# Attention over a history: the last group in parts of 8 and 5 steps, groups 2 and 6 in six loads, products between the scores

## The chip, the cores and the metric

One Trainium2 chip, all 8 of its cores, each with its own share of the batch and no exchange between them. The metric is the device time of the slowest core in microseconds.

## What is computed

For each of 2048 targets (width 128) there is a history of 200 rows of 128 floats and a mask. Attention with 4 heads of 32:

```python
q = target_item @ W_q.T
k = history_sequence @ W_k.T
v = history_sequence @ W_v.T
scores = einsum('bhd,bhld->bhl', q, k) / sqrt(32)
scores = where(mask != 0, scores, -inf)
out = einsum('bhl,bhld->bhd', softmax(scores), v)
return out.reshape(B, 128) @ W_o.T
```

All of it is float32. The history is 210 MB, 26 MB of it for each core, and is by far the largest thing that is read.

## The kernel before

**Algebra.** k and v are never formed. W_q and W_k are multiplied into one matrix, and each target gives for each head a vector u; the score of a history row is its product with u. The context of a head is the weighted sum of raw history rows, and W_v and W_o are folded into one matrix, outW, applied once at the end.

**Groups and steps.** A core has 256 targets, in 8 groups of 32. A group's history lies in a buffer x (four buffers, group g in x[g % 4]) as 128 partitions by 12 full steps of 512 columns and a last one of 256, T = 13 steps in all. LOADS names the DMAs of a group by their steps: (0,4), (4,8), (8,13) in most groups, four loads in groups 2 and 6, seven in the last. Units 0 to 6 are the whole groups; the last group is two units, A1 (steps 0 to 6) and B1 (6 to 13), each with its own maximum and exponential, joined at the end by factors (joint_factors, ctx_part).

**The stages of a unit.**
1. SP (the DMA queue) issues the loads in order, one DMA each. From group 4 on it first waits until the weighted products of the group four before it are done (ctx_ready), as that frees the buffer.
2. VectorE transposes each load in 32x32 blocks (transpose_rows, L296) into xT.
3. TensorE makes the scores, `scores(u, piece)`: a product that puts the mask in (L524, only in piece 0), then for the steps of the piece 32 matmuls (L535), and for the last half step 16 (L543). A piece waits until the transpositions of its loads are done. `pieces(u)` cuts a unit in two: at the start of the group's final load, which is step 8 in most groups and step 10 in groups 2 and 6.
4. VectorE takes the maximum over the unit (take_max, L300). ScalarE makes the exponential with its sum (exponential, L407). VectorE transposes the probabilities (transpose_probs, L309) and takes the reciprocal of the sum (L312).
5. ScalarE and GpSimd, for B1 VectorE too, spread them by small copies into the block-diagonal weights (copy_weights, L208): ScalarE has nine copies, or six for B1.
6. TensorE makes the weighted sums of history rows, `weighted(u, half)`: L570 for the full steps, L577 for the last one. A half of a whole group is steps 0 to 6 or 6 to 13.
7. ScalarE normalises the context (normalize_ctx, L427), TensorE transposes it (transpose_ctx, L591), ScalarE copies it to ctxT (copy_ctxT, L432).
8. `project(n)` multiplies ctxT by outW (L598), project(0) for groups 0 to 3 and project(1) for 4 to 7, in four products of which the profile shows two matmuls each; ScalarE copies the result (copy_y, L438) and SP stores it.

**Order.** Every engine's order is written by hand. On TensorE groups 0 to 6 run in a loop of two turns of four groups, of which the second turn has three: scores of a group, then the weighted products of the group before it, with a context's transposition between its halves. After the loop come the two units of the last group. VectorE's order in a group is: first load, maximum of the group before, second load, probabilities of the group before, the other loads. On all engines an instruction that waits holds up what is queued behind it. These are TensorE's last calls:

```python
scores(A1, 0)
weighted(WHOLE - 1, 0)
transpose_ctx(WHOLE - 2)
scores(B1, 0)
scores(B1, 1)
weighted(WHOLE - 1, 1)
weighted(A1, 0)
transpose_ctx(WHOLE - 1)
weighted(B1, 0)
project(0, range(0, 2))
transpose_ctx(LAST)
project(0, range(2, H))
project(1, range(H))
```

Of the kernel before, what the change touches and what calls it, by code (L numbers as in the profile page):

```python
# [15 lines left out]
T = FULL + 1  # L16
# [4 lines left out]
LOOPED = 4  # L21
# [5 lines left out]
FINE_LOADS = [(0, 4), (4, 8), (8, 10), (10, T)]  # L27
# [7 lines left out]
def target_attention(nc, consts, hist, mask, y):  # L35
# [11 lines left out]
    H = D // HD  # L47
# [7 lines left out]
    WHOLE = GROUPS - 1  # L55
    LAST = GROUPS - 1
    UNITS = [(g, 0, T) for g in range(WHOLE)] + [(LAST, 0, 6), (LAST, 6, T)]
# [3 lines left out]
    def pieces(u):  # L61
        final = LOADS[u][-1][0] if u < WHOLE else None
        return [(0, final), (final, T)] if u < WHOLE else [(0, 6)] if u == A1 else [(6, 11), (11, T)]
# [25 lines left out]
    with ctx:  # L89
# [197 lines left out]
        def _(dve):  # L287
# [10 lines left out]
            def take_max(u):  # L298
                dve.wait_ge(scores_ready, u + 1)
                nc.vector.reduce_max(negmax[:, u:u + 1], ps_scores[u % 2][:, score_columns(u).start:S + 1], AX.X,  # L300
                                     negate=True).then_inc(negmax_ready, 1)
# [52 lines left out]
            transpose_rows(0, 0)  # L354
            nc.vector.memset(weights[0][:], 0.0).then_inc(weights_zeroed, 1)  # L355
            transpose_u(0)
            transpose_rows(0, 1)
# [3 lines left out]
            transpose_rows(0, 2)  # L361
            for u in range(1, WHOLE):
                transpose_rows(u, 0)
                take_max(u - 1)
                if u == LOOPED:
                    dve.wait_ge(masked_later_ready, 1)
                    nc.vector.tensor_copy(masked[:], masked_later[:]).then_inc(masked_ready, 1)
                transpose_rows(u, 1)
                transpose_probs(u - 1)
                for i in range(2, len(LOADS[u])):  # L370
                    transpose_rows(u, i)
            transpose_rows(A1, 0)
            take_max(WHOLE - 1)
            transpose_rows(A1, 1)
            transpose_probs(WHOLE - 1)
            transpose_rows(A1, 2)
            transpose_rows(B1, 3)
# [22 lines left out]
        def _(act):  # L400
# [85 lines left out]
            exponential(A1)  # L486
            copy_ctxT(WHOLE - 2)
# [12 lines left out]
            copy_y(0)  # L500
# [4 lines left out]
        def _(pe):  # L505
# [87 lines left out]
            def project(n, heads):  # L593
                g0, g1 = PROJECTED[n]
                rows = GROUP * (g1 - g0)
                pe.wait_ge(ctxT_copied, g1 - 1)
                for h in heads:
                    last = nc.tensor.matmul(y_bank[n][0:rows, 0:D], ctxT[:, h, GROUP * g0:GROUP * g1], outW[:, h, :],  # L598
                                            start=(h == 0), stop=(h == H - 1))
                if h == H - 1:  # L600
                    last.then_inc(y_ready, 1)
# [36 lines left out]
            with pe.Fori(0, 2):  # L638
                for u in range(LOOPED - 1):
                    scores(u, 0)  # L640
                    scores(u, 1)
                    if u == 0:
                        with pe.If_ne(turn, 0):
                            weighted(LOOPED - 1, 0)
                            transpose_ctx(LOOPED - 2)
                            weighted(LOOPED - 1, 1)
                    else:
                        weighted(u - 1, 0)
                        if u == 1:
                            with pe.If_ne(turn, 0):  # L650
                                transpose_ctx(LOOPED - 1)
                        else:
                            transpose_ctx(u - 2)
                        weighted(u - 1, 1)
# [14 lines left out]
            scores(A1, 0)  # L669
            weighted(WHOLE - 1, 0)  # L670
# [7 lines left out]
            project(0, range(0, 2))  # L678
            transpose_ctx(LAST)
            project(0, range(2, H))  # L680
            project(1, range(H))
# [37 lines left out]
```

## Time and profile before

| | us |
|---|---|
| median of 3 runs | 105.34 |
| lowest, highest | 105.17, 106.0 |
| the profiled execution, its own time | 105.18 |
| its slowest core, first to last instruction (core 7) | 103.6 |
| its fastest core (core 5) | 101.3 |
| core 7 busy: TensorE, VectorE, ScalarE, GpSimd | 75.7, 74.1, 45.1, 26.2 |
| core 7: share of the span in which the chain that ended last lay on DMA, on TensorE | 41%, 27% |

The span runs from the first to the last instruction of a core; the time of the execution is a little longer. The profile gives the granted clock of TensorE, 1.00 for 2.4 GHz and 0.50 for 1.2 GHz. Busy times of an engine are over the whole span and say little of the end, where the loads are over.

### The profile page before, as it was taken

What the parts mean: (1) busy time and instruction counts of PE and PEld (TensorE: products, weight loads), DVE (VectorE), ACT (ScalarE), POOL (GpSimd) and SP (SyncE); (2) the same over time, 40 slices, a digit from 0 to 9 for tenths busy, and PEclk for the clock granted to TensorE, in tenths of its full rate; (3) what the DMA queues carried; (4) which work ended last, traced back from release to release, by engine and by line L of the source; (5) the groups of instructions that cost most, each with busy time, mean ns of one, the idle gap of its engine ahead of it and who ended that gap; (6) DMA issues with size and microseconds to landing.
All of it is one profiled execution on the core that took longest, in us unless ns stands there. A gap on an engine that the chain in (4) does not pass through costs nothing.

```text
span 103.6 us, 3778 instructions; the slowest of 8 cores (101.3 to 103.6 us)
## 1 busy us (share of the span) xinstructions
PE 75.7 (73%) x1534; PEld 51.5 (50%) x1534; DVE 74.1 (72%) x82; ACT 45.1 (44%) x161; POOL 26.2 (25%) x82
## 2 busy tenths in 40 slices
PE   0159455850299948980999869999919999899791
PEld 0133120440047825840478638738705786697670
DVE  3803897898796992999625998997999099937210
ACT  2240159702580277029602194283237028588321
POOL 5600998000520070007000160070033007143000
PEclk9999976997559999998558999999997599999999
DMA  0969999999999999999999999999999960000001
GB/s 5 315 190 332 292 328 335 310 331 354 346 353 316 342 344 350 337 306 358 352 318 317 361 311 342 319 339 314 348 317 348 344 220 14 6 0 6 6 0 51
DMA packets 4909, 27.13 MB, mean 262 GB/s; under 512 B 544, under 2 KB 928, under 8 KB 2464
## 3 DMA queue, kind: packets, MB, share of 16 engines
q1 hardware_dynamic: 4896, 26.95, 78.6%
q8 instruction: 9, 0.15, 0.6%
q14 instruction: 4, 0.03, 0.1%
HBM read 26.81 MB, written 0.13 MB: 260 GB/s over the span
## 4 chain that ended last, share of the span: by engine, by line
DMA 41%; PE 27%; issue 11%; DVE 9%; ACT 7%; SPq 2%; ACTq 0%; DVEq 0%
DMA x<-hist 41%; PE ps_scores L535 14%; PE ps_ctx L570 6%; DVE xT L296 4%; ACT weights L208 3%; PE ps_scores L543 3%; ACT keys L447 2%; DVE probsT L309 2%; DVE weights L355 1%; SPq L231 1%; PE ps_y L598 1%; PE ps_ctx L598 1%; PE ps_trans L591 1%; DVE negmax L300 1%; ACT outW L470 1%
## 5 line engine op out<-in xcount | busy, mean ns | idle before, releaser
L296 DVE STREAM_TRANSPOSE xT<-x 128x2048 f32<-128x2048 f32 (+5 forms) x30 | 57.7, 1939 | 10.6 <-DMA x<-hist 10.4
L535 PE MATMUL ps_scores<-xT,keys 128*32 128x128 f32 (+6 forms) x544 | 29.1, 368 | 7.5 <-DVE xT L296 4.4
L208 POOL COPY weights<-probsT 32x104 f32<-32x104 f32 (+2 forms) x60 | 15.6, 260 | 62.0 <-DVE probsT L309 53.6
L208 ACT COPY weights<-probsT 32x104 f32<-32x104 f32 (+2 forms) x78 | 20.8, 267 | 15.5 <-DVE probsT L309 12.7
L535 PEld LDWEIGHTS ps_scores<-xT,keys 128*32 128x32 f32 x544 | 17.8, 125 | 18.4 <-issue 14.8
L570 PE MATMUL ps_ctx<-x,weights 128*32 128x128 f32 x768 | 24.3, 274 | 0.5 <-ACT weights L208 0.4
L570 PEld LDWEIGHTS ps_ctx<-x,weights 128*32 128x32 f32 x768 | 20.1, 110 | 2.0 <-issue 1.1
L407 ACT ACTIVATE probs<-ps_scores,negmax 128x416 f32<-128x416 f32 (+2 forms) x9 | 5.1, 569 | 24.3 <-DVE negmax L300 24.3
L300 DVE TENSOR_REDUCE negmax<-ps_scores 128x1 f32<-128x417 f32 (+2 forms) x9 | 4.7, 527 | 8.8 <-PE ps_scores L543 8.8
L524 PE MATMUL ps_scores<-masked,picks 128*128 128x416 bf16 (+2 forms) x9 | 3.1, 343 | 8.3 <-issue 8.3
L524 PEld LDWEIGHTS ps_scores<-masked,picks 128*128 128x128 bf16 x9 | 0.9, 103 | 10.4 <-issue 10.4
L447 ACT COPY keys<-x 32x128 f32<-32x128 f32 x16 | 4.8, 300 | 2.9 <-DVE x L320 2.7
L543 PE MATMUL ps_scores<-xT,keys 128*64 128x32 f32 x128 | 5.7, 236 | 0.0
L543 PEld LDWEIGHTS ps_scores<-xT,keys 128*64 128x64 f32 x128 | 4.9, 151 | 1.5 <-issue 1.3
L309 DVE STREAM_TRANSPOSE probsT<-probs 128x416 f32<-128x416 f32 (+2 forms) x9 | 4.8, 530 | 0.7 <-ACT probs L407 0.7
L447 ACT COPY keys<-uT 32x128 f32<-32x128 f32 x16 | 4.8, 301 | 0.2
L509 PE MATMUL ps_y<-zeros 128*128 128x512 bf16 x6 | 2.7, 623 | 2.1 <-DVE x L320 2.1
L606 PE MATMUL ps_trans<-ident,x 128*128 128x128 f32 x2 | 0.7, 434 | 4.8 <-DMA x<-consts 4.8
L432 ACT COPY ctxT<-ps_trans 128x128 f32<-128x128 f32 x8 | 2.1, 261 | 3.9 <-PE ps_trans L591 3.9
L577 PE MATMUL ps_ctx<-x,weights 128*64 128x128 f32 x32 | 3.5, 298 | 0.0
L214 POOL TENSOR_SCALAR masked<-mask_in,wrong_half 128x192 bf16<-128x192 int32 x2 | 1.9, 926 | 5.8 <-DMA mask_in<-mask 5.8
L591 PE MATMUL ps_trans<-ident,ctx_rows 128*128 128x128 f32 x8 | 2.5, 318 | 0.8 <-ACT ctx_rows L427 0.6
(61 smaller groups left out, 44.4 us busy)
## 6 DMA issues: line engine op xcount, KB each, us to landing
x<-hist SPq DMA_DIRECT2D x14, 1024.0 KB, 16.7
x<-hist SPq DMA_DIRECT2D x5, 1152.0 KB, 20.3
x<-hist SPq DMA_DIRECT2D x7, 512.0 KB, 13.4
x<-hist SPq DMA_DIRECT2D x2, 640.0 KB, 22.9
x<-consts SPq DMA_DIRECT2D x1, 384.0 KB, 3.6
x<-hist SPq DMA_DIRECT2D x1, 384.0 KB, 15.3
x<-hist SPq DMA_DIRECT2D x1, 256.0 KB, 14.8
mask_in<-mask SPq DMA_DIRECT2D x1, 200.0 KB, 7.9
```

The lines of the kernel that those rows point to most:

```text
L208: last = engine_copy(weights[g % 2][QUAD * a:QUAD * (a + 1), t0:t1, tile, a, :], probsT[g % 2][QUAD * tile:QUAD * (tile + 1), t0:t1, a, :])
L296: nc.vector.transpose(xT[g % 2][:, c0:c1], x[k][:, c0:c1]).then_inc(xT_ready, 1)
L300: nc.vector.reduce_max(negmax[:, u:u + 1], ps_scores[u % 2][:, score_columns(u).start:S + 1], AX.X, negate=True).then_inc(negmax_ready, 1)
L309: nc.vector.transpose(probsT[g % 2][:, t0:t1].rearrange("p t a m -> p (t a m)"), probs[g % 2][:, t0:t1].rearrange("p t j -> p (t j)")).the ...
L407: nc.scalar.activation(probs[g % 2][:, t0:t1].rearrange("p t j -> p (t j)"), ps_scores[u % 2][:, score_columns(u)], ACT.Exp, bias=negmax[: ...
L447: last = nc.scalar.copy(keys[rows, :, n0:n0 + TILES, a].rearrange("p b n h i -> p b h n i"), uT[c][rows].rearrange("p (b h n i) -> p b h n ...
L524: nc.tensor.matmul(ps_scores[u % 2][:, cols], picks[:, n0:n0 + TILES].rearrange("p n a h b -> p (n a h b)"), masked[:, t0:t1].rearrange("p ...
L535: last = nc.tensor.matmul(ps_scores[u % 2][QUAD * tile:QUAD * (tile + 1), first:first + (full - s0) * QUAD], keys[:, b, n0 + tile].rearran ...
L543: last = nc.tensor.matmul(ps_scores[u % 2][64 * pair:64 * (pair + 1), S - QUAD:S], keys[:, b, n0 + 2 * pair:n0 + 2 * pair + 2].rearrange(" ...
L570: op = nc.tensor.matmul(ctx_bank(u)[QUAD * tile:QUAD * (tile + 1), :], held[:, t, tile].rearrange("p a m -> p (a m)"), x[g % XBUFS][:, at: ...
L577: op = nc.tensor.matmul(ctx_bank(u)[64 * pair:64 * (pair + 1), :], held[:, FULL, 2 * pair:2 * pair + 2].rearrange("p s a m -> p (s a m)"), ...
L591: nc.tensor.transpose(ps_trans[:, 0:P], ctx_rows[g % 2][:], ident[:]).then_inc(ctxT_ready, 1)
```

## The change

The last group is cut at step 8 and not at step 6. Groups 2 and 6 come in six loads, and all whole groups have their score pieces cut at step 8. In groups 2 and 6 TensorE makes the first half of the older group's weighted products between the two pieces. VectorE's order is rewritten by the loads' steps: loads that begin before step 4 come ahead of the maximum; in the last group (2,4) is now ahead of the maximum of unit 6. project(0) is one block behind scores(A1, 0), and its copy stands behind A1's exponential on ScalarE.

```diff
--- before.py
+++ after.py
@@ -24,7 +24,7 @@
 
 
 WHOLE_LOADS = [(0, 4), (4, 8), (8, T)]
-FINE_LOADS = [(0, 4), (4, 8), (8, 10), (10, T)]
+FINE_LOADS = [(0, 2), (2, 4), (4, 6), (6, 8), (8, 10), (10, T)]
 LOADS = [FINE_LOADS if g % LOOPED == 2 else WHOLE_LOADS for g in range(7)] + [[(0, 2), (2, 4), (4, 6), (6, 8), (8, 10), (10, 11), (11, T)]]
 
 
@@ -54,13 +54,12 @@
 
     WHOLE = GROUPS - 1
     LAST = GROUPS - 1
-    UNITS = [(g, 0, T) for g in range(WHOLE)] + [(LAST, 0, 6), (LAST, 6, T)]
+    UNITS = [(g, 0, T) for g in range(WHOLE)] + [(LAST, 0, 8), (LAST, 8, T)]
     NU = len(UNITS)
     A1, B1 = range(NU - 2, NU)
 
     def pieces(u):
-        final = LOADS[u][-1][0] if u < WHOLE else None
-        return [(0, final), (final, T)] if u < WHOLE else [(0, 6)] if u == A1 else [(6, 11), (11, T)]
+        return [(0, 8), (8, T)] if u < WHOLE else [(0, 8)] if u == A1 else [(8, 11), (11, T)]
 
     def halves(u):
         return [(0, 6), (6, T)] if u < WHOLE else [UNITS[u][1:]]
@@ -351,30 +350,37 @@
             dve.wait_ge(halves_ready, 6)
             nc.vector.tensor_scalar(wrong_end[:], right_end[:], 0.0, None, ALU.is_equal).then_inc(wrong_ready, 1)
             set_floor(0)
-            transpose_rows(0, 0)
+            rows0 = [[i for i, (t0, _) in enumerate(LOADS[0]) if t0 // 4 == n] for n in range(2)]
+            for i in rows0[0]:
+                transpose_rows(0, i)
             nc.vector.memset(weights[0][:], 0.0).then_inc(weights_zeroed, 1)
             transpose_u(0)
-            transpose_rows(0, 1)
+            for i in rows0[1]:
+                transpose_rows(0, i)
             transpose_u(1)
             dve.wait_ge(uT_ready, 2)
             set_floor(1)
-            transpose_rows(0, 2)
+            for i in range(rows0[1][-1] + 1, len(LOADS[0])):
+                transpose_rows(0, i)
             for u in range(1, WHOLE):
-                transpose_rows(u, 0)
+                early = [i for i, (t0, _) in enumerate(LOADS[u]) if t0 < 4]
+                later = [i for i, (t0, _) in enumerate(LOADS[u]) if t0 >= 4]
+                for i in early:
+                    transpose_rows(u, i)
                 take_max(u - 1)
                 if u == LOOPED:
                     dve.wait_ge(masked_later_ready, 1)
                     nc.vector.tensor_copy(masked[:], masked_later[:]).then_inc(masked_ready, 1)
-                transpose_rows(u, 1)
+                transpose_rows(u, later[0])
                 transpose_probs(u - 1)
-                for i in range(2, len(LOADS[u])):
+                for i in later[1:]:
                     transpose_rows(u, i)
             transpose_rows(A1, 0)
+            transpose_rows(A1, 1)
             take_max(WHOLE - 1)
-            transpose_rows(A1, 1)
+            transpose_rows(A1, 2)
             transpose_probs(WHOLE - 1)
-            transpose_rows(A1, 2)
-            transpose_rows(B1, 3)
+            transpose_rows(A1, 3)
             transpose_rows(B1, 4)
             take_max(A1)
             transpose_rows(B1, 5)
@@ -484,6 +490,7 @@
                 if u + LOOPED < GROUPS:
                     place_keys(u + LOOPED)
             exponential(A1)
+            copy_y(0)
             copy_ctxT(WHOLE - 2)
             spread_weights(A1)
             exponential(B1)
@@ -497,7 +504,6 @@
             act.wait_ge(factor_ready, 1)
             nc.scalar.activation(ctx_part[:], ctx_bank(A1), ACT.Copy, scale=factor[:, 0:1]).then_inc(part_scaled, 1)
             copy_ctxT(LAST)
-            copy_y(0)
             copy_y(1)
 
 
@@ -590,15 +596,14 @@
                 pe.wait_ge(ctxT_copied, g + 3 if g < 2 else g - 1)
                 nc.tensor.transpose(ps_trans[:, 0:P], ctx_rows[g % 2][:], ident[:]).then_inc(ctxT_ready, 1)
 
-            def project(n, heads):
+            def project(n):
                 g0, g1 = PROJECTED[n]
                 rows = GROUP * (g1 - g0)
                 pe.wait_ge(ctxT_copied, g1 - 1)
-                for h in heads:
+                for h in range(H):
                     last = nc.tensor.matmul(y_bank[n][0:rows, 0:D], ctxT[:, h, GROUP * g0:GROUP * g1], outW[:, h, :],
                                             start=(h == 0), stop=(h == H - 1))
-                if h == H - 1:
-                    last.then_inc(y_ready, 1)
+                last.then_inc(y_ready, 1)
 
             pe.wait_ge(ident_ready, 1)
             pe.wait_ge(const_loaded, 16)
@@ -638,19 +643,21 @@
             with pe.Fori(0, 2):
                 for u in range(LOOPED - 1):
                     scores(u, 0)
+                    if u == 2:
+                        weighted(u - 1, 0)
                     scores(u, 1)
                     if u == 0:
                         with pe.If_ne(turn, 0):
                             weighted(LOOPED - 1, 0)
                             transpose_ctx(LOOPED - 2)
                             weighted(LOOPED - 1, 1)
-                    else:
+                    if u == 1:
                         weighted(u - 1, 0)
-                        if u == 1:
-                            with pe.If_ne(turn, 0):
-                                transpose_ctx(LOOPED - 1)
-                        else:
-                            transpose_ctx(u - 2)
+                        with pe.If_ne(turn, 0):
+                            transpose_ctx(LOOPED - 1)
+                        weighted(u - 1, 1)
+                    if u == 2:
+                        transpose_ctx(u - 2)
                         weighted(u - 1, 1)
                 with pe.If_eq(turn, 0):
                     scores(LOOPED - 1, 0)
@@ -667,6 +674,7 @@
                     pe.sem_inc(ctxT_copied, -LOOPED)
                 pe.reg_alu(turn, turn, 1, ALU.add)
             scores(A1, 0)
+            project(0)
             weighted(WHOLE - 1, 0)
             transpose_ctx(WHOLE - 2)
             scores(B1, 0)
@@ -675,10 +683,8 @@
             weighted(A1, 0)
             transpose_ctx(WHOLE - 1)
             weighted(B1, 0)
-            project(0, range(0, 2))
             transpose_ctx(LAST)
-            project(0, range(2, H))
-            project(1, range(H))
+            project(1)
 
 
 NCORES = 8
```

## Rows read from the trace of the kernel before

**Rows 1.** Cores: time from first to last instruction, and mean granted clock.

```profile
core 4: 102.9 us, clock 0.917
core 7: 103.6 us, clock 0.901
```

**Rows 2.** Windows, core 7: busy time of engines, granted clock, DMA share, GB/s.

```profile
70.00:75.60 5.60, 5.47 (x150) 4.32 (x150) 4.70 (x3) 1.38 (x5) 0.00 (x0) 1.00 0.98 331
75.60:79.00 3.40, 1.17 (x20) 0.75 (x24) 3.40 (x6) 2.27 (x9) 1.88 (x7) 1.00 0.99 323
79.00:82.40 3.40, 3.40 (x60) 2.21 (x54) 1.20 (x2) 0.74 (x3) 0.00 (x0) 0.51 0.99 363
```

**Rows 3.** Timeline of VectorE, core 7: start, length, instruction, idle time before it.

```profile
70.71 2.31 DVE L296 STREAM_TRANSPOSE xT<-x 128x2048 f32<-128x2048 f32 x1 [0.75 <-DMA x<-hist]
...
73.69 2.31 DVE L296 STREAM_TRANSPOSE xT<-x 128x2048 f32<-128x2048 f32 x1 [0.20 <-DMA x<-hist]
75.93 0.57 DVE L309 STREAM_TRANSPOSE probsT<-probs 128x416 f32<-128x416 f32 x1
...
76.46 3.74 DVE L296 STREAM_TRANSPOSE xT<-x 128x1024 f32<-128x1024 f32 x3
82.96 0.59 DVE L300 TENSOR_REDUCE negmax<-ps_scores 128x1 f32<-128x417 f32 x1 [2.75 <-PE ps_scores L543]
...
85.16 3.47 DVE L296 STREAM_TRANSPOSE xT<-x 128x1024 f32<-128x1024 f32 x3
```

**Rows 4.** Timeline of core 4, VectorE and TensorE, around group 6's scores.

```profile
77.27 3.74 DVE L296 STREAM_TRANSPOSE xT<-x 128x1024 f32<-128x1024 f32 x3
...
78.64 2.81 PE L535 MATMUL ps_scores<-xT,keys 128*32 128x320 f32 x64 [1.09 <-DVE xT L296]
...
82.15 0.59 DVE L300 TENSOR_REDUCE negmax<-ps_scores 128x1 f32<-128x417 f32 x1 [1.14 <-PE ps_scores L543]
```

**Rows 5.** Timeline of TensorE, core 7, from group 5's scores to the end.

```profile
67.76 1.93 PE L535 MATMUL ps_scores<-xT,keys 128*32 128x256 f32 x32
...
71.11 0.66 PE L543 MATMUL ps_scores<-xT,keys 128*64 128x32 f32 x16
...
77.83 4.22 PE L535 MATMUL ps_scores<-xT,keys 128*32 128x320 f32 x64 [2.25 <-DVE xT L296]
...
86.53 1.51 PE L535 MATMUL ps_scores<-xT,keys 128*32 128x192 f32 x32
88.46 1.52 PE L570 MATMUL ps_ctx<-x,weights 128*32 128x128 f32 x48 [0.43 <-ACT weights L208]
...
90.26 1.59 PE L535 MATMUL ps_scores<-xT,keys 128*32 128x160 f32 x64
...
96.31 0.30 PE L591 MATMUL ps_trans<-ident,ctx_rows 128*128 128x128 f32 x1 [0.61 <-ACT ctx_rows L427]
96.65 1.52 PE L570 MATMUL ps_ctx<-x,weights 128*32 128x128 f32 x48
...
99.47 0.67 PE L598 MATMUL ps_y<-outW,ctxT 128*128 128x128 f32 x4
100.14 1.13 PE L598 MATMUL ps_ctx<-outW,ctxT 128*128 128x128 f32 x8
```

**Rows 6.** Timeline of VectorE, core 0, last group's first load and the maximum.

```profile
79.71 1.25 DVE L296 STREAM_TRANSPOSE xT<-x 128x1024 f32<-128x1024 f32 x1 [0.25 <-DMA x<-hist]
81.72 0.59 DVE L300 TENSOR_REDUCE negmax<-ps_scores 128x1 f32<-128x417 f32 x1 [0.77 <-PE ps_scores L543]
```

**Rows 7.** Timeline of ScalarE, core 7, the end.

```profile
85.63 2.58 ACT L208 COPY weights<-probsT 32x104 f32<-32x104 f32 x9 [1.23 <-DVE probsT L309]
...
90.49 2.15 ACT L208 COPY weights<-probsT 32x48 f32<-32x48 f32 x9
93.04 0.45 ACT L407 ACTIVATE probs<-ps_scores,negmax 128x224 f32<-128x224 f32 x1 [0.40 <-DVE negmax L300]
...
94.19 1.48 ACT L208 COPY weights<-probsT 32x56 f32<-32x56 f32 x6 [0.42 <-DVE probsT L309]
```

## The prediction

> **What bounds the kernel now.** I read the spans of the cores first [rows 1]. The profiled execution took 105.18 us and its slowest core spans 103.6, so 1.6 us lie around the span. The median of the three runs, 105.34, is 0.16 above this execution. Then the DMA column of the windows [rows 2]: in each of these stretches, late as they are, the 16 DMA engines are still busy 0.98 to 0.99 of the time and bring 323 to 363 GB/s. The loads bound the middle. Whatever an engine wins there is waited away at the next load: the transposition of group 6's first load stands idle 0.75 us for its data, the next one 0.20 us [rows 3]. So only the end counts, from group 6's first products to the store.
>
> Read VectorE there next [rows 3]. After group 5's probabilities (75.93) it transposes the rest of group 6 and the first load of the last group (three instructions, 3.74 us) and then sits idle 2.75 us, until TensorE has finished group 6's scores. The maximum of unit 6, at 82.96, is the point from which the end is a fixed chain. I call its start M. From M to the end of the span core 7 needs 103.6 - 82.96 = 20.6 us, core 4 102.9 - 82.15 = 20.75 [rows 1, 3, 4]. I take 20.7.
>
> On TensorE [rows 5] the first product piece of group 6 waits for load (8,10), starts at 77.83 and takes 4.22 us. Its stretch ran at a granted clock of 0.51, the lower level (1.2 GHz), after one in which TensorE was busy 1.17 of 3.40 us [rows 2]. On core 4 the same 64 matmuls took 2.81 us [rows 4].
>
> **Part 1: groups 2 and 6 in six loads, pieces cut at 8 steps.** DVE instructions follow each other at these pitches: 75.93 to 76.46 for probabilities and reciprocal, 0.53; a 1024-column load 1.15 (3.47 for three at 85.16, the last of which shows its tail); a maximum 0.5 [rows 3]. Splitting a 2048-column load costs 2 x 1.15 - 2.24 = 0.06 us. The scores' first piece now waits for load (6,8), not (8,10), and (6,8) lies 1.15 us earlier in VectorE's queue. On core 7 the half load also lands before the whole one, and the 0.75 us wait goes, and 0.2 us behind it: first piece at 77.83 - 1.15 - 0.9 = 75.8. On core 4, which did not wait there, at 78.64 - 1.15 = 77.5 [rows 4].
>
> SP issues two more loads for groups 2 and 6. Its queue has them out long before the data moves, as the DMA engines never run dry [rows 2]; price nothing. If that cover failed, each would delay the stream by its issue, some tenths. In group 2 the products of group 1 move ahead, so its buffer comes free a little earlier; the stream is full, and that is worth nothing.
>
> **Part 2: products between the scores.** The pieces are now 8 steps, 1.93 us for 256 columns, then the first half of weighted(5), 1.45 us by pitch, then 128 columns, half of that and so 1.0, and the ends, 0.6 [rows 5]. Scores of 6 complete at 77.5 + 1.9 + 1.45 + 1.6 = 82.45 on core 4. That is 0.3 later than before: the moved half costs 1.45 in front, the earlier start gives 1.15. On core 7 it is 80.8, more than 2 us sooner, mostly because the gap ahead of the scores closes and the clock has no reason to fall there.
>
> VectorE now has one more transposition, (2,4) of the last group, ahead of the maximum. On core 4 it ends at 77.27 + 3.74 + 1.15 = 82.15, so TensorE decides and M = 82.5, against 82.15. On core 7 the load has to land first. From the landing at 73.6 (transposition at 73.69) to it lie 0.52 + 0.66 + 0.52 + 0.52 = 2.23 MB, at 0.34 MB/us 6.5 us: 80.1, and with 0.1 + 1.15 the maximum starts at M = 81.4, 1.5 sooner. On core 0 the first load of the last group was itself waited for, 79.71 [rows 6]. The next comes 1.5 us later, so M = 81.15 + 0.1 + 1.15 = 82.4, against 81.72.
>
> **Part 3: the last group in 8 and 5 steps, project(0) early.** Times from M. Before: scores(A1) start at 86.53 - 82.96 = 3.57, weighted(6) at 5.5 (after 0.43 idle for ACT's copies), scores(B1) at 7.3, done 9.45; ACT's copies for B1 11.2 to 12.7, transposition of context 6 at 13.35, weighted(B1) 13.7 to 15.57 [rows 5, 7]. After, VectorE does maximum, (4,6), probabilities, (6,8): 0.5 + 1.15 + 0.53 + 1.15 + 0.2 = 3.55, the same start. Then all of it is TensorE's:
> scores(A1) 1.93 in place of 1.51 (+0.4), to 5.5; project(0), eight matmuls like those of 1.13 us at 100.14 [rows 5], to 6.65. The weights of group 6 are there at 5.5, so this project(0) is fully on the path. weighted(6) first half 1.45, transposition and mask product 0.35: scores(B1) from 8.45. They have 96 + 32 columns in place of 160 + 32, between 1.1 and 1.5 us in place of 1.59, and the ends 0.6: done at 10.2 to 10.6. weighted(6) rest, 48 + 4 matmuls, 1.75 as in weighted(B1), weighted(A1) 64 matmuls 2.0: 13.95 to 14.35.
>
> ACT beside it: copy_y(0) stands between exponential(A1) and copy_ctxT(5), but project(0) is done at 6.65 and context 5 comes only at 8.5, so it is hidden. If project(0) were late, ctxT(5), A1's weights and B1's exponential would stand behind it. From 8.5, ctxT and nine copies of 64 columns (between 0.239 for 48 and 0.286 for 104, so 0.25) end at 10.95; the exponential of B1 at 10.95 to 11.2, its six copies 1.15 later and 1.4 long, normalisation 0.4, transposition possible at 14.05 to 14.3 [rows 7]. So both engines give about 14.2, against 13.35. weighted(B1) has 32 + 4 matmuls, 1.0 + 0.37 in place of 1.5 + 0.37: 14.2 + 0.34 + 1.4 = 15.95, against 15.57: +0.4.
>
> At the very end, project(0)'s two halves leave. The first ran while VectorE made the last context rows. The second, 0.67 us at 99.47, ran while ACT copied that context, and project(1) started at 100.14, where the copy (99.73 + 0.27) ends anyway [rows 5]. It gains 0 to 0.2; I take 0. So 1.1 us of work leaves a place where it was covered and comes to one where it is not.
>
> **The sum.** Ends = M + 20.7 + 0.4. Core 7: 81.4 + 21.1 = 102.5. Core 0: 103.5. Core 4: 82.5 + 21.1 = 103.6. The slowest core is again at 103.6, only another one, and 103.6 + 1.6 + 0.16 = 105.4 us. Bounds: M 0.4 either way, since landings decide it; end -0.3 (scores(B1) at its short bound, project(0)'s leaving worth 0.2) to +0.6. That is 104.6 to 106.3.
>
> The Trainium skill, page "DMA: Bandwidth & Descriptors", section "Bandwidth", says to batch DMAs to 1 MiB or more for at least 75% of peak. That speaks against the change, which cuts four 1 MiB loads into 512 KB ones. The trace does not show such a loss: the stretch of 1 MiB loads brought 331 GB/s and one of the last group's 512 KB loads 363 [rows 2]. If the rule held with a loss of 10% on the two groups, that would be an estimated 0.1 x 6.4 MB / 0.34 = 1.9 us; it is rival 3.
>
> **Rivals.** 1. The clock falls in the new gap. Before, TensorE ran from scores(6) into scores(A1) without a pause. After, weighted(5) ends near M + 1.4 and scores(A1) wait for (6,8) until M + 3.55, so 1.5 to 2.5 us are idle. On core 7 an idle stretch of 2.25 us was followed by one at half clock, and the first part of the scores took 4.22 in place of 2.81, 1.4 more, with some tenths in the ends behind it, so 1.6 [rows 2, 4, 5]; on core 4, with 1.09 idle, they were not slowed. What follows the new gap is all on TensorE's path, so a core that loses its clock ends up to 1.6 later. If that is core 0 or 4: 105.4 + 0.8 to 1.6, say 106.8. It decides the time as soon as one of the late cores is hit; if only early ones are, core 7's 102.5 + 1.6 = 104.1 moves the result 0.5. Against it: TensorE also loses its present gap of 1.1 to 2.25 us. Slower side.
>
> 2. project(0) is covered. If ACT's weights for 6 come late, as they do today by 0.43, or scores(A1) start earlier because VectorE has less to do, the 1.1 us find a place; the end is then M + 20.2, and with M at its lower bound: 82.1 + 20.2 + 1.76 = 104.0. For it: ACT is on the chain today. Against: TensorE is 1.15 behind the weights by my sum. Faster side.
>
> 3. The small loads bring less per us: 1 to 2 us, 106.9. Against it, the 363 above.
>
> 4. The split does nothing in groups 2 and 6, as the loads bound both; then M moves only by the extra transposition and the end by 0.4: 105.8, within the first range.
>
> **How the numbers follow.** My forecast 0.48, with rival 4 in it; rival 1 0.30; rival 2 0.17; rival 3 0.05. A measurement here can tell about 1% from no change. Faster by over 1% (under 104.3): rival 2, 0.16. Slower by over 1% (over 106.4): rivals 1 and 3, 0.34, less the cases of rival 1 where only early cores are hit, 0.04, plus the upper edge of the first case, 0.03: 0.33. Within 1%: 0.51. The range leaves out about a tenth at each end: 104.2 to 106.9.
>
> **What the changed profile would show.** Step 1: scores(6) start near 76 on a core like 7, with hardly any idle time before them. Step 2: the maximum of unit 6 near 81.4 where the clock fell before, 82.2 to 82.5 on the others, with VectorE's idle time before it nearly gone. Step 3: an idle gap of 1.5 to 2.5 us ahead of scores(A1), then TensorE busy without a pause to the transposition of context 6; M to the end 21.1. I am wrong if weighted(6) still waits for ACT behind project(0), if M does not come later on cores at full clock, or if the clock falls in the new gap on many cores.

## The result and the profile after

The changed kernel is **slower by 1.5%**: the ratio of the compared runs is 1.0149 [1.0114, 1.0183]. Its 12 compared runs have a mean of 106.55 us; the kernel before has a median of 105.04 over 26 runs. (Left out of every comparison are executions in which one die, half of the cores, ran longer at a lower clock, or which took over 1.5% more than the kernel's fastest; for the changed kernel these are 17 of 29, and with them its median is 107.3, 2.2% above 105.04.) The forecast was 105.4 and a change within 1%; the range, 104.2 to 106.9, holds what came. The nearest case is rival 1, 106.8.

The 1.5 us have two addresses. In the compared runs the slowest core of the changed kernel spans 104.29 us on average and 2.26 us lie around the span. In the kernel before, 1.5 to 1.7 us lie around it in each of its 69 runs beside the experiments, and 1.6 in the profiled execution, which leaves about 103.5 in it. So about 0.8 us came in the spans and **0.7 outside them**. The profiled execution took 107.01 us.

The spans of the cores, which answer to [rows 1]:

```profile
core 0: 104.1 us, clock 0.934
core 1: 104.5 us, clock 0.932
...
core 4: 104.8 us, clock 0.930
...
core 6: 103.9 us, clock 0.899
core 7: 102.9 us, clock 0.945
```

Next VectorE of core 7 around M, the start of unit 6's maximum, in place of [rows 3]. The 2.75 us of idle time ahead of the maximum are down to 0.20, and M is 82.13 in place of 82.96.

```profile
79.61 2.32 DVE L295 STREAM_TRANSPOSE xT<-x 128x1024 f32<-128x1024 f32 x2
82.13 0.59 DVE L299 TENSOR_REDUCE negmax<-ps_scores 128x1 f32<-128x417 f32 x1 [0.20 <-PE ps_scores L549]
82.64 1.23 DVE L295 STREAM_TRANSPOSE xT<-x 128x1024 f32<-128x1024 f32 x1
```

TensorE of core 7, an undisturbed core, in place of [rows 5]. Group 6's scores start at 77.31 without idle time and take 1.93 us, at the full clock. Behind them stands the new gap, then scores(A1) at 85.70, project(0) and weighted(6) one after the other.

```profile
77.31 1.93 PE L541 MATMUL ps_scores<-xT,keys 128*32 128x256 f32 x32
79.03 1.52 PE L576 MATMUL ps_ctx<-x,weights 128*32 128x128 f32 x48
80.34 1.08 PE L541 MATMUL ps_scores<-xT,keys 128*32 128x128 f32 x32
...
85.70 1.93 PE L541 MATMUL ps_scores<-xT,keys 128*32 128x256 f32 x32 [1.39 <-DVE xT L295]
87.56 1.16 PE L604 MATMUL ps_y<-outW,ctxT 128*128 128x128 f32 x8
88.65 1.52 PE L576 MATMUL ps_ctx<-x,weights 128*32 128x128 f32 x48
...
90.43 1.16 PE L541 MATMUL ps_scores<-xT,keys 128*32 128x96 f32 x64
...
96.06 0.30 PE L597 MATMUL ps_trans<-ident,ctx_rows 128*128 128x128 f32 x1 [0.18 <-issue]
96.40 1.08 PE L576 MATMUL ps_ctx<-x,weights 128*32 128x128 f32 x32
...
99.45 1.13 PE L604 MATMUL ps_ctx<-outW,ctxT 128*128 128x128 f32 x8 [0.50 <-ACT ctxT L438]
```

Now core 4, the slowest one. On VectorE M is at 81.89. Behind it two transpositions of the last group wait 0.21 us each for their data, which puts the end of the gap at 4.15 us after M in place of 3.57:

```profile
81.89 0.55 DVE L299 TENSOR_REDUCE negmax<-ps_scores 128x1 f32<-128x417 f32 x1
82.66 1.25 DVE L295 STREAM_TRANSPOSE xT<-x 128x1024 f32<-128x1024 f32 x1 [0.21 <-DMA x<-hist]
83.83 0.57 DVE L308 STREAM_TRANSPOSE probsT<-probs 128x416 f32<-128x416 f32 x1
84.65 2.49 DVE L295 STREAM_TRANSPOSE xT<-x 128x1024 f32<-128x1024 f32 x2 [0.21 <-DMA x<-hist]
```

On its TensorE the same 32 matmuls that took 1.93 on core 7 take 3.10, after 2.95 us idle, and the first project(0) matmuls are slow too, 1.62 in place of 1.16:

```profile
86.04 3.10 PE L541 MATMUL ps_scores<-xT,keys 128*32 128x256 f32 x32 [2.95 <-DVE xT L295]
89.08 1.62 PE L604 MATMUL ps_y<-outW,ctxT 128*128 128x128 f32 x8
90.62 1.52 PE L576 MATMUL ps_ctx<-x,weights 128*32 128x128 f32 x48
```

The windows of core 4 (columns as in [rows 2]) show the granted clock: TensorE is busy 0.50 of 3.40 us in the gap, and the next stretch has a mean of 0.60, most of it at the lower level, 1.2 GHz.

```profile
82.60:86.00 3.40, 0.50 (x5) 0.13 (x3) 3.13 (x5) 1.81 (x7) 1.25 (x5) 1.00 0.73 249
86.00:89.40 3.40, 3.36 (x33) 1.91 (x34) 1.29 (x2) 1.88 (x7) 0.64 (x3) 0.60 0.04 15
```

With M the spans of all eight cores can be split. Before, M lay at 81.74 on average and from there to the end every core needed 20.64 to 20.75. After:

| core | M | M to end | scores(A1) start after M | their length | what is in it |
|---|---|---|---|---|---|
| 0 | 83.42 | 20.68 | 3.57 | 1.93 | undisturbed |
| 1 | 82.17 | 22.33 | 3.57 | 1.93 | last store lands late |
| 2 | 81.17 | 20.93 | 3.76 | 1.93 | data late |
| 3 | 80.98 | 21.12 | 3.96 | 1.93 | data late |
| 4 | 81.89 | 22.91 | 4.15 | 3.10 | data late, clock |
| 5 | 81.38 | 21.32 | 4.15 | 1.93 | data late |
| 6 | 81.65 | 22.25 | 3.53 | 2.64 | clock |
| 7 | 82.13 | 20.77 | 3.57 | 1.93 | undisturbed |

M hardly moved on average (81.85); M to end is 0.84 longer. Of this mean, the two slow clocks give 0.41 (1.63 and 1.62 us on two of eight cores, project(0) included), late data 0.22, core 1's store 0.19, the undisturbed chain 0.02. Core 4 is 20.70 + 0.58 of late data + 1.63 of clock = 22.91.

The time goes by the slowest core and not by the mean. Core 4 ends at 104.8, core 1, whose clock held, at 104.5, so the clock alone adds 0.3 us to this execution. Where late stores are set aside too, core 0 with its late M is next, at 104.1.

Core 1's last store. The row has the issues of both stores, project(0)'s at 89.2 and the last at 101.2, and the time from issue to landing: up to 3.0 us, where the same core took at most 2.0 before. At 101.7 a load of engine code begins, of which the next paragraphs tell.

```profile
L250 SPq DMA_DIRECT2D y<-y_out x2: 344/344/344, 89.2 to 101.2; - x2
...
DMA to landing us min/median/max: 2.8/2.9/3.0
```

**Outside the span.** Queue q8 carries engine code in loads of 16 KB. The DMA view of core 0, cut to 90 to 112 us, shows the rate in 40 slices of 0.55 us and the queue's row. A slice with 30 GB/s is one such load (30 x 0.55 = 16.5 KB). The span ends at 104.1, the y data go in the slices with 20 and 99, and the last 30 is the 30th slice, at 106.0 to 106.5: a code load 2 us *after* the last instruction.

```profile
GB/s 0 30 112 0 5 3 0 0 30 0 0 0 0 0 0 0 0 0 0 0 0 0 0 20 99 0 0 0 0 30 0 0 0 0 0 0 0 0 0 0
...
q8 instruction: 3, 0.05, 1.1%
```

Before, on all eight cores, the last of these loads came at most 17.5 us after M, over 3 us ahead of the end. After, it came 22.9 to 23.5 after M on cores 0, 5 and 7, 19.5 on core 1 (beside the store that landed late), and is missing from the record of the other four.

### The profile page after: what moved, and what is told of

Read it like the earlier page. It is cut to its first block, busy times and chain, and to the rows that moved or that the text cites. A ratio compares the mean times of both kernels' runs of the same rounds, so it can differ in the third digit from the quotient of the medians.

```text
span 104.1 us, 3789 instructions; the slowest of 8 cores (102.1 to 104.8 us)
## 1 busy us (share of the span) xinstructions
PE 77.9 (75%) x1534; PEld 52.6 (51%) x1534; DVE 74.2 (71%) x86; ACT 45.0 (43%) x161; POOL 26.2 (25%) x82
## 4 chain that ended last, share of the span: by engine, by line
PE 47%; DMA 19%; issue 17%; DVE 9%; ACT 3%; SPq 2%; DVEq 0%; ACTq 0%
PE ps_scores L541 22%; DMA x<-hist 19%; PE ps_ctx L576 14%; DVE xT L295 6%; PE ps_scores L549 4%; ACT keys L453 2%; SPq L230 2%; PE ps_ctx L583 2%; PE ps_scores L530 2%; PE ps_trans L597 1%; DVE weights L356 1%; PE ps_ctx L604 1%; PE ps_y L604 1%; ACT outW L476 1%; DVE x L319 1%
## 5 line engine op out<-in xcount | busy, mean ns | idle before, releaser
L295 DVE STREAM_TRANSPOSE xT<-x 128x1024 f32<-128x1024 f32 (+5 forms) x34 | 57.7, 1725 | 9.3 <-DMA x<-hist 9.2
L541 PE MATMUL ps_scores<-xT,keys 128*32 128x256 f32 (+3 forms) x544 | 29.6, 368 | 4.5 <-DVE xT L295 2.8
L576 PE MATMUL ps_ctx<-x,weights 128*32 128x128 f32 x768 | 26.1, 284 | 5.5 <-issue 5.4
L576 PEld LDWEIGHTS ps_ctx<-x,weights 128*32 128x32 f32 x768 | 21.3, 114 | 3.1 <-issue 2.1
L597 PEld LDWEIGHTS ps_trans<-ident,ctx_rows 128*128 128x128 f32 x8 | 1.1, 144 | 7.1 <-issue 7.1
L433 ACT ACTIVATE ctx_rows<-ps_ctx,inverse 128x128 f32<-128x128 f32 x7 | 2.6, 367 | 3.2 <-PE ps_ctx L583 3.1
## 6 DMA issues: line engine op xcount, KB each, us to landing
x<-hist SPq DMA_DIRECT2D x5, 1152.0 KB, 19.8
```

The lines of the kernel that those rows point to most:

```text
L295: nc.vector.transpose(xT[g % 2][:, c0:c1], x[k][:, c0:c1]).then_inc(xT_ready, 1)
L541: last = nc.tensor.matmul(ps_scores[u % 2][QUAD * tile:QUAD * (tile + 1), first:first + (full - s0) * QUAD], keys[:, b, n0 + tile].rearran ...
L576: op = nc.tensor.matmul(ctx_bank(u)[QUAD * tile:QUAD * (tile + 1), :], held[:, t, tile].rearrange("p a m -> p (a m)"), x[g % XBUFS][:, at: ...
```

## The experiments

Twelve kernels, on three chips; each ratio is against the kernel before on the same chip. "Around" is a run's time less its longest span, the mean of the compared runs. The last two columns are of each kernel's one profiled execution.

| kernel | ratio | around, us | cores with slow scores(A1) | mean M to end, us |
|---|---|---|---|---|
| e1 project last | 1.0061 [1.0012, 1.0109] | 2.11 | 1 | 20.12 |
| e2 project in the gap | 0.9989 [0.9929, 1.0049] | 2.15 | 0 | 19.90 |
| e3 filler | 1.0177 [1.0108, 1.0246] | 2.37 | 0 | 21.06 |
| e4 groups 2 and 6 only | 0.9987 [0.9932, 1.0042] | 1.58 | 0 | 20.73 |
| e5 the change again | 1.0206 [1.0145, 1.0267] | 2.36 | 1 | 21.35 |
| e6 its code shifted | 1.0151 [1.0101, 1.0202] | 1.64 | 4 | 21.75 |
| e7 gap and shift | 0.9931 [0.9873, 0.9990] | 1.61 | 0 | 20.24 |
| e8 before, shorter code | 1.0028 [0.9990, 1.0067] | 1.72 | 0 | 20.64 |
| e9 filler and shift | medians 106.88, 105.56 | 1.57 | 1 | 21.18 |
| e10 last and shift | 1.0026 [0.9986, 1.0066] | 1.57 | 6 | 21.35 |
| e11 last group only | 1.0015 [0.9979, 1.0052] | 1.64 | 0 | 20.62 |
| e12 6 and 7, gap, shift | 0.9941 [0.9912, 0.9969] | 1.53 | 0 | 20.87 |

### Where project(0) stands: e1 and e2

e1 puts project(0) behind weighted(B1, 0), e2 ahead of scores(A1, 0):

```diff
             scores(A1, 0)
-            project(0)
...
             weighted(B1, 0)
+            project(0)
```

```diff
-            exponential(A1)
             copy_y(0)
+            exponential(A1)
...
-            scores(A1, 0)
             project(0)
+            scores(A1, 0)
```

> The changed kernel with project(0) back in one block behind weighted(B1), and its copy behind the last context copy; the rest as changed. Theory (the moved product lies on TensorE's path): from the maximum of unit 6 to the start of weighted(6) 5.5 us in place of 6.5, the end of weighted(B1) about 0.9 earlier, project(0) covered at the end but for 0.2; spans 0.7 to 1.0 us shorter than the changed kernel, ratio to the kernel before about 1.006. Rival (the loss is the clock, which falls in the gap ahead of scores(A1)): the gap stays 1.4 to 3 us and cores are hit as often, so the ratio stays at 1.010 to 1.015.

> The changed kernel with project(0) and its copy ahead of scores(A1) and of A1's exponential. Path theory: the idle gap ahead of scores(A1) holds the 1.1 us, weighted(6) starts 5.5 us behind the maximum of unit 6, all of it behind is 1.1 earlier than in the changed kernel. Clock theory: the gap falls from 1.4 to 3.0 us to 0.3 to 1.9, and fewer cores show the lower clock in scores(A1). Both together: ratio 0.993 to 1.000; path alone 1.004; clock alone 1.005 to 1.010 with weighted(6) still at 6.5.

Both bring weighted(6) back from 6.5 to 5.5 us after M, and M to the end on undisturbed cores from 20.7 to 19.8 to 20.1. So **project(0) on TensorE's path cost 0.85 us**, and the 8 and 5 cut without it is that much shorter than the chain before. In e1 the clock still fell on one core; in e2, where 1.16 us of project(0) stand in the gap, on none. Both still have 2.1 to 2.2 us around the span, which eats what the spans won: in e2 the mean of the longest spans is 0.7 below the kernel before, the time equal to it.

### The clock alone: e3

```diff
+            keep_busy(8, ps_y[:])
             scores(A1, 0)
```

> The changed kernel with eight products of zeros (128x512, bf16, 1.7 us at the full clock) into a bank that is overwritten later, between weighted(5) and scores(A1). Clock theory: no core shows scores(A1) of over 2 us, the slowest cores lose 1.6 us, ratio 1.000 to 1.005. Path theory alone: nothing changes or it is up to 0.3 slower where the gap is only 1.4, ratio 1.015.

The eight products of zeros kept the clock on all cores, but they run into the scores:

```profile
85.69 1.90 PE L515 MATMUL ps_y<-zeros 128*128 128x512 bf16 x8
87.43 0.27 PE L530 MATMUL ps_scores<-masked,picks 128*128 128x256 bf16 x1
87.63 1.93 PE L541 MATMUL ps_scores<-xT,keys 128*32 128x256 f32 x32
89.50 1.16 PE L604 MATMUL ps_y<-outW,ctxT 128*128 128x128 f32 x8
```

These are rows of e3's core 4 on TensorE, with no idle time left and scores(A1) 0.26 us later than undisturbed. The fill was too long, 2.37 us still lay around the span, and the kernel was no faster: 1.0177, where the clock as the cause would have given at most 1.005. The clock held on all cores here, but the run doesn't show what the clock is worth.

### One half of the change each: e4 and e11

e4 has the split loads, the pieces of 8 steps and the interleaving in groups 2 and 6, and the last group in 6 and 7, project(0) in one block late. e11 has 8 and 5 with project(0) in the gap, the loads and order of group 6 of before, and the 30 products of e6.

```diff
-FINE_LOADS = [(0, 4), (4, 8), (8, 10), (10, T)]
+FINE_LOADS = [(0, 2), (2, 4), (4, 6), (6, 8), (8, 10), (10, T)]
...
+        return [(0, 8), (8, T)] if u < WHOLE else [(0, 6)] if u == A1 else [(6, 11), (11, T)]
```

```diff
+    UNITS = [(g, 0, T) for g in range(WHOLE)] + [(LAST, 0, 8), (LAST, 8, T)]
...
+            project(0)
             scores(A1, 0)
```

> Parts 1 and 2 of the change alone: groups 2 and 6 in six loads, pieces at 8 steps, products between the scores of groups 2 and 6; the last group in 6 and 7 steps, its order and project(0) (in one block at the end) as before. If the last group's part is what costs: ratio 0.992 to 1.000, as the maximum of unit 6 comes up to 1.5 us sooner where the clock fell before, and the way from it to the end is 20.7. If the middle part costs: ratio over 1.005, with the maximum later than before. The gap ahead of scores(A1) should be shorter, 0.5 to 1.5, as only (4,6) is waited for.

> The last group in 8 and 5 steps with project(0) in the gap and the 30 small products, but groups 2 and 6 as in the kernel before (four loads, piece cut at step 10, no products between). If the middle part of the change is worth nothing, as its 1.3 us of products ahead of the second piece eats the 1.15 of the earlier start: ratio 0.993, as with it. If the middle part gains: 0.997 to 1.003, since scores of unit 6 find the clock low on one or two cores, as in the kernel before. If it costs: below 0.990.

Neither half alone moves the time. e11 differs from e7 below in its old middle part alone, 1.0015 against 0.9931, on different chips and with intervals that overlap by 0.1%. By the terms set before e11 ran, this says that the new middle part gains, some 0.8%. e4 has the new middle part too and shows no such gain, so its worth stays open. In e11 scores(6) wait again for the later load; with them comes the old clock fault, on three of eight cores. TensorE of core 1, and below it of core 2, 2.81 and 4.34 us for the same 64 matmuls:

```profile
77.66 2.81 PE L542 MATMUL ps_scores<-xT,keys 128*32 128x320 f32 x64 [2.03 <-DVE xT L296]
```

```profile
78.06 4.34 PE L542 MATMUL ps_scores<-xT,keys 128*32 128x320 f32 x64 [2.26 <-DVE xT L296]
```

In the eleven kernels that have the new order of group 6 (the changed one and e1 to e7, e9, e10, e12) scores(6) took 1.93 on all 88 cores; in the kernel before, e8 and e11 they were slow on 2, 1 and 3 of 8.

### The code: e5, e6, e8

e5 is the changed kernel unaltered, beside e6, which has 30 small products of zeros more at the start, where TensorE waits for its constants anyway, so that all its later TensorE code lies further on. e8 is the kernel before with keep_busy(2) in place of keep_busy(6), four products less.

```diff
             keep_busy(6, ps_y[:])
+            for _ in range(30):
+                nc.tensor.matmul(ps_y[:, 0:32], zeros[:, 0:P], zeros[:, 0:32], start=True, stop=True)
```

> The changed kernel itself, for its spans on the same chip as the kernels beside it. All theories: ratio 1.011 to 1.018. Theory of the late code load (the last 16 KB of TensorE's code is fetched beside the last store or after the last instruction, and what lies outside the span grows from 1.5 to 2.1 us and more): time less the slowest core's span 1.5 to 3.2 us, mean 2.3. Rival (clock and tail alone): 1.5 to 1.6 as in the kernel before.

> The changed kernel with 30 small products of zeros (32 columns) behind the six that it has at the start, where TensorE waits for the first load: they move every later instruction 60 places on in TensorE's code. Late code load: on every core the last 16 KB are fetched 3 us or more before the end, time less span is 1.5 to 1.6, no store takes over 2 us, and the ratio falls by about 0.007 to 1.008. Clock and tail alone: nothing changes, ratio 1.015, time less span as in the changed kernel.

> The kernel before with two products of zeros at its start in place of six, eight instructions less in TensorE's code. Late code load: the last 16 KB are asked for later, on some cores beside the store or after the last instruction; time less span over 1.6 in a good part of the runs, ratio 1.003 to 1.008. Rival (the load comes late for another reason than its place in the code, as the last group's new parts): 1.5 to 1.6 in every run and ratio 1.000.

e5 repeats the loss. In e6 the time around the span is back at 1.64, where e5 has 2.36. The ratio is 1.0151 and not the 1.008 that was expected; it lies 0.55% under e5's, with intervals that overlap, and the mean of the longest spans is no shorter (104.6 against 104.5). And core 0's view from 90 to 112 us has no load after the y data (slices 24 and 25); the last one is at 98.8:

```profile
GB/s 0 0 119 0 0 0 30 0 0 0 0 0 0 0 0 0 30 0 0 0 0 0 0 9 110 0 0 0 0 0 0 0 0 0 0 0 0 0 0 0
...
q8 instruction: 2, 0.03, 0.6%
```

Its profiled execution drew the clock fault on four cores, with 2.70 to 3.61 us in place of 1.93, so its mean M to end is the longest here. e1 and e2 against e10 and e7 show the same step: 2.11 and 2.15 become 1.57 and 1.61. In e8 the last load stands at 22.8 us after M on two cores and one of six runs had 2.6 us around its span, the rest 1.5 to 1.7: the fault can be given to the kernel before, but seldom and with no clear effect on its time. e4 runs as many TensorE products as the changed kernel, 1,534 in both profiles, and has no late load (last one 15.2 to 17.4 after M). So **the number of products alone doesn't decide it**; what else does is open.

The profiles of all fourteen kernels agree. The six with a load after a core's last instruction (changed, e1, e2, e3, e5, e8) have 2.2 to 3.3 us around the span of that execution, the eight without one 1.5 to 1.6.

The Trainium skill, page "Runtime: NRT & Kernel Launch", section "Instruction fetch mechanics", says that code is refilled in 16 KiB blocks through the sequencer's own DMA queue and that crossing a block's boundary is mostly hidden. The loads of 16 KB on q8 agree with the first. The second doesn't hold for a load at the end of the program: 0.5 to 0.7 us of the time goes with it, by the three pairs above. Nor does it hold for every load before. On TensorE of core 7 of the changed kernel 47 of the 48 products of weighted(2, 0) run at 52.19, and the last one, which waits for nothing that the profile shows, only at 57.64, 2.4 us after a load on q8 began (timeline cut to 50 to 84 us):

```profile
52.19 1.51 PE L576 MATMUL ps_ctx<-x,weights 128*32 128x128 f32 x47
57.64 0.37 PE L576 MATMUL ps_ctx<-x,weights 128*32 128x128 f32 x1 [3.94 <-issue]
```

Such a break of 0.8 to 4.8 us in one run of products stands there on 60 of 64 cores of the eight kernels without the 30 products. With them it stands on 9 of 48 and takes at most 1.9. The history loads are running then, so it need not cost time, but it makes TensorE late for the groups behind it. The 30 products thus move more than the last load, and no run separates the two.

### Both cures: e7 and e12, and two that miss: e9 and e10

e7 is e2 with the 30 products. e12 is e4 with project(0) and copy_y(0) in the gap and the 30 products. e10 is e1 with them; e9 is e6 with a fill half as long as e3's, keep_busy(4), ahead of scores(A1).

> The changed kernel with project(0) in the gap ahead of scores(A1), and the 30 small products at the start. If both the path (0.85 us) and the code load (0.7 us) are real they add: maximum of unit 6 to the end 19.85, time less span 1.5, ratio 0.990 to 0.995. Path alone: 0.999 as before with project(0) in the gap.

> Groups 2 and 6 as changed, the last group in 6 and 7 steps as before, project(0) in the gap, the 30 small products. If the 8 and 5 cut is what gives the 0.8 us shorter end once project(0) is off the path: maximum of unit 6 to the end 20.6, ratio 0.996 to 1.001. Rival (the product's place gives it, the cut nothing): maximum to the end 19.8, ratio 0.993.

> The changed kernel with the 30 small products at the start (late code load cured) and four products of zeros (128x512, 0.85 us at the full clock) in the gap ahead of scores(A1). Clock theory (the lower clock in the gap's wake costs the slowest cores up to 1.6 us): no core shows scores(A1) over 2 us, ratio 1.004 to 1.009 where the shift alone gave 1.015. Rival (what is left of the loss is the path and the late data alone): ratio 1.015 again.

> The changed kernel with the 30 small products at the start and project(0) in one block at the end. Path theory: maximum of unit 6 to the end 19.95, 0.75 less than in the changed kernel, time less span 1.5 to 1.7, ratio 0.998 to 1.004 with the clock still falling on one or two cores in eight. Rival (project(0)'s place is worth nothing once code and clock are cured): 1.010 and over.

This is TensorE of e7, core 3. The first row is project(0) in the gap; after it scores(A1) run at the full clock and weighted(6) follow at once:

```profile
82.36 1.16 PE L604 MATMUL ps_y<-outW,ctxT 128*128 128x128 f32 x8
...
85.29 1.93 PE L541 MATMUL ps_scores<-xT,keys 128*32 128x256 f32 x32 [1.66 <-DVE xT L295]
87.23 1.52 PE L576 MATMUL ps_ctx<-x,weights 128*32 128x128 f32 x48
```

And TensorE of e10, core 5. The gap is empty and the scores take nearly twice as long:

```profile
85.01 3.62 PE L541 MATMUL ps_scores<-xT,keys 128*32 128x256 f32 x32 [2.14 <-DVE xT L295]
88.36 1.58 PE L576 MATMUL ps_ctx<-x,weights 128*32 128x128 f32 x48
```

e7 and e12 are the only kernels clearly faster than before, by 0.7% and 0.6%, both intervals clear of 1. The means of their longest spans over the compared runs are both 0.8 below the kernel before. e7's chain behind M is shorter on undisturbed cores (19.8 against 20.7), but data that land late take 0.4 of it back. e12's chain has the 20.6 to 20.8 us on undisturbed cores that were expected if the cut gives the shorter end, and its ratio is nevertheless below the 0.996 to 1.001 that went with it. So between the two cuts the times decide nothing. e9 gives little: two of its six runs are too few for a ratio, and one core lost its clock in spite of the fill, since there its data came late and 2.64 us stayed idle. e10 lost the clock on six of eight cores in its profiled execution, where one or two were expected, and still measured 1.0026, as the shorter chain pays for it.

Over the profiled executions with project(0) out of the gap and no fill (changed, e1, e5, e6, e10) scores(A1) were slow on 14 of 40 profiled cores; over e2, e3, e4, e7, e11 and e12, where something fills it or it is short, on none of 48, and over e9 on one of 8. The length of the gap sorts the 40: TensorE stood idle 1.39 to 1.64 us ahead of scores(A1) on 16 of them, of which none was slow, and 1.75 to 2.98 us on 24, of which 14 were. Of the 16 short gaps 12 are on cores where TensorE's scores(6) decide M, the 24 long ones all on cores where VectorE or its data decide it, as TensorE is then through with weighted(5) earlier. That is part of why the share varies from 1 to 6 cores by run; which of the long gaps are hit no run here explains. In each of the six executions with a slow core (these five and e9) the slowest core of all was one of the slow ones, 0.3 to 1.3 us behind the slowest whose clock held.

## Why the prediction was half right

- **The loads bound the middle, only the end counts: right.** Core 7's stretch from 75.6 to 79.0 moved 359 GB/s at a DMA share of 1.00, beside the 323 of [rows 2]. e4, with the same six loads, measured 0.9987. So rival 3 falls, and its 1.9 us with it.
- **Part 1 and 2, M: mechanism right, values within 1 us.** Idle time ahead of scores(6) and of the maximum went as described. Core 4 came at 81.89 (82.5 was forecast), core 7 at 82.13 (81.4), core 0 at 83.42 (82.4). On cores 0, 1 and 7 TensorE decided, with its scores started 4.82 ahead of M (I had 4.95 from the pieces), but right behind weighted(4) and its mask product and not at 76: on core 7 scores(5) already ran at 69.40, in place of 67.76 [rows 5]. The delay was there in group 4, where the maximum stood idle 3.10 us for TensorE's scores (VectorE, core 7), behind the break of 3.94 us in weighted(2, 0) shown above, which this core didn't have in the profile before:

```profile
65.79 0.59 DVE L299 TENSOR_REDUCE negmax<-ps_scores 128x1 f32<-128x417 f32 x1 [3.10 <-PE ps_scores L549]
```

I had built M from one stretch of one core and held what lay before it fixed. The bound of 0.4 for M was too narrow; it missed by up to 1.0. The sign that M comes later at full clock isn't clear either: it came earlier on cores 3 (80.98, before 81.75) and 4 (81.89, before 82.15).
- **project(0) fully on the path: right.** It runs from 5.43 to 6.52 after M, and e1 and e2 price it at 0.85 of the 1.1 us. Rival 2 is refuted: the weights were there.
- **Term "+0.4 at the end": mis-sized.** Measured under 0.1 (20.68 and 20.77 against 20.70). The transposition of context 6 came 13.93 after M, where I had 14.2, as scores(B1) started at 8.30 and had 1.16 us for both column parts together; and weighted(B1) ended at 15.72, not 15.95.
- **Data on time behind M: wrong, an unstated assumption.** I let (4,6) and (6,8) be there when VectorE asks. On four of eight cores they weren't; 0.2 to 0.6 us each, and a longer gap for the clock to fall in. An earlier M on a full stream moves the wait behind M, it doesn't remove it.
- **Rival 1 should have been the likeliest (it had 0.30).** Two of eight cores were hit, one of them the slowest, at 1.6 us each as priced. With the slowest of eight cores counting, a fault on 14 of 40 reached the slowest core in each of the five profiled executions, but with 0.3 to 1.3 us of its 1.6, as the hit core is not always a late one. I treated it as a question of which core, and didn't work that out. (Rivals 1 and 3 have 0.35 together, not the 0.34 of the prediction's sum.)
- **"1.6 us around the span" as a constant: wrong.** It became 2.26, and 0.7 of the 1.5 us lost are there. No rival had it, and neither did any have the 1.5 us that core 1 lost to its last store. Nothing in the profile before shows it but the list of code loads, the last of them over 3 us before the end.
- That the range held is in part luck: it was made for other terms. The lost clock, the late data and the 0.7 outside the span pushed upward, and the term of 0.4 at the end was too high. The forecast itself, no change within 1%, did not come.

## What to carry to other kernels

A block of TensorE's work that was covered at the end costs time where it isn't (0.85 us here), and a new gap elsewhere costs the clock on some cores (1.6 us each); on eight cores count the chance that *any* late core is hit. Put independent work, here project(0), into the gap: with it there and the code shifted, the same changes gave 0.993 [0.987, 0.999] where the changed kernel gave 1.021 [1.015, 1.027] on the same chip. When a time moves and the spans don't, take time less span for every run, and look in the DMA view for code loads at the end; adding some instructions at a free place tells whether it goes away with them.

## What the runs showed of the hardware

- A 16 KB code load that comes 2 us after the last instruction goes with a mean of 2.1 to 2.4 us (1.5 to 3.3 by run) between span and time, against 1.5 to 1.7; 30 added products at the start removed it in three pairs of kernels.
- A 64 KB store is late when a code load on q8 begins beside it. The fourteen profiles have 224 stores, two for each core:

| a code load begins | stores | issue to landing, us |
|---|---|---|
| between the store's issue and its landing | 53 | 2.06 to 3.30 |
| within the last us ahead of the issue | 33 | 1.54 to 2.41 |
| neither | 138 | 1.54 to 1.62 |

Only the last store counts for the span. It landed after 1.54 to 1.62 us on 108 of 112 cores. The four others had a code load beside it: core 1 of the changed kernel (3.01) and of e5 (2.75), cores 5 and 6 of e10 (1.98 and 1.99). So a code load cost core 1 of the changed kernel 1.5 us inside its span as well. No run moved such a load alone.

- TensorE's clock was at its lower level after some long idle stretches and not after others: core 4 of the changed kernel took 3.10 us for the 32 matmuls after 2.95 us idle, core 5 of the same execution 1.93 after 2.98 us.
